# Edge-node pass of a four-layer graph stack: both wide additions from POOL to DVE, a second x3 buffer, another order of steps

## What was changed

In the edge-node pass only: the step add3 on POOL (x3 + a4 rows into n_x3b) is gone, and sum3 on DVE adds the a4 rows to n_u3 in place after its own addition. The edge form of add0 on POOL is gone, and part0 on DVE builds n_u0 in three operations instead of two in outr[0]. x3 alternates between n_x3 and n_x3b, so apply3 waits for readers two units back. load_a4 waits for u3_ready. POOL keeps only put. PLAN["edge_nodes"] has other shifts and positions. Code for the pass over all nodes keeps its operations.

```diff
--- before.py
+++ after.py
@@ -200,11 +200,12 @@
         "copy0": (3, 17.93), "second": (8, 19.2), "root": (1, 19.33),
     },
     "edge_nodes": {
-        "relu1": (6, 1), "turn_n": (5, 2), "apply3": (5, 3), "hidden0": (6, 4), "apply4": (7, 5), "part0": (2, 6),
-        "turn3": (5, 7), "sum2": (4, 8), "second": (6, 9), "relu0": (6, 10), "copy_n": (5, 11), "sum1": (3, 12),
-        "add3": (6, 13), "turn0": (2, 14), "stats1": (2, 15), "load_a1": (3, 16), "sum3": (6, 17), "load_n1": (5, 18),
-        "load": (2, 19), "add0": (2, 20), "copy3": (5, 21), "hidden1": (5, 22), "load_a2": (3, 23), "copy0": (2, 24),
-        "load_a4": (5, 25), "root": (0, 27), "put": (7, 29), "scale": (0, 30), "product0": (2, 31),
+        "apply3": (5, 0.89), "product0": (2, 1.06), "copy_n": (5, 1.44), "relu1": (6, 3.22), "turn3": (4, 3.26),
+        "second": (5, 3.42), "part0": (2, 4.32), "load_a4": (8, 4.56), "hidden0": (4, 7.93), "sum2": (4, 8.91),
+        "sum1": (3, 9.1), "apply4": (7, 9.51), "sum3": (6, 10.55), "copy3": (5, 10.87), "turn0": (1, 11.4),
+        "load": (3, 11.9), "load_a2": (5, 12.49), "load_a1": (4, 13.38), "relu0": (5, 13.5), "turn_n": (3, 14.03),
+        "root": (2, 14.48), "load_n1": (6, 15.45), "stats1": (2, 15.63), "scale": (2, 15.9), "hidden1": (4, 16.47),
+        "put": (6, 17.47), "copy0": (2, 17.51),
     },
 }
 
@@ -1387,6 +1388,10 @@
             def tiles(self, u):
                 return tiles_in(u) if self.edges else UT
 
+            def x3(self, u):
+
+                return n_x3b if self.edges and u.parity else n_x3
+
             def span(self, ap, u):
 
                 start = 0 if first(u.no) else (u.no - 1) * UE + FIRST_NODES
@@ -1428,7 +1433,7 @@
 
                 def load_a4(u):
                     nt = self.tiles(u)
-                    need(sp, Q("x3b_ready"), u.done - 1)
+                    need(sp, Q("u3_ready"), u.done - 1)
                     hold(sp, S)
                     sp.dma_start(uh[:, 0:nt, :], rows(tabs["a4"], u)).then_inc(Q("a4_in"), 16)
 
@@ -1450,25 +1455,11 @@
                 Q = self.Q
 
                 def add0(u):
-                    nt = self.tiles(u)
                     need(pool, Q("u0_turned"), u.done - 1)
                     need(pool, Q("n1_stats"), u.done - 1)
                     pool.wait_ge(Q("x_in"), u.done * 16)
-                    if self.edges:
-                        pool.wait_ge(Q("u0_part"), u.done)
-                        pool.tensor_tensor(n_u0[:, 0:nt, :], outr[0][:, 0:nt, :], n_xin[:, 0:nt, :], ALU.add
-                                           ).then_inc(Q("u0_ready"), 1)
-                    else:
-                        pool.tensor_tensor(n_u0[:, :, :], n_xin[:, :, :], over(c3_row), ALU.add
-                                           ).then_inc(Q("u0_ready"), 1)
-
-                def add3(u):
-                    nt = self.tiles(u)
-                    need(pool, Q("u3_ready"), u.done - 1)
-                    pool.wait_ge(Q("a4_in"), u.done * 16)
-                    pool.wait_ge(Q("x3_done"), u.done)
-                    pool.tensor_tensor(n_x3b[:, 0:nt, :], n_x3[:, 0:nt, :], uh[:, 0:nt, :], ALU.add
-                                       ).then_inc(Q("x3b_ready"), 1)
+                    pool.tensor_tensor(n_u0[:, :, :], n_xin[:, :, :], over(c3_row), ALU.add
+                                       ).then_inc(Q("u0_ready"), 1)
 
                 def put(u):
                     nt = self.tiles(u)
@@ -1490,7 +1481,9 @@
                             in_offset=bass.IndirectOffsetOnAxis(ap=column(dst_idx, u.no * DT + j), axis=0)
                         ).then_inc(Q("dst_in", u.parity), 16)
 
-                return {"dst_gather": dst_gather, "add3": add3, "add0": add0, "put": put}
+                if self.edges:
+                    return {"put": put}
+                return {"dst_gather": dst_gather, "add0": add0}
 
             def pe_steps(self, pe):
                 Q = self.Q
@@ -1511,7 +1504,7 @@
                     else:
                         need(pe, Q("u3_ready"), u.done - 1)
                     pe.wait_ge(Q("x3_done"), u.done)
-                    turn_over(pe, psB0, n_x3, nt).then_inc(Q("x3_turned"), 1)
+                    turn_over(pe, psB0, self.x3(u), nt).then_inc(Q("x3_turned"), 1)
 
                 def turn_n(u):
 
@@ -1588,9 +1581,10 @@
                     self.apply(act, u, 3, "apply4", n_u3, n_out, "out_done", self.tiles(u))
 
                 def apply3(u):
-                    need(act, Q("x3_turned"), u.done - 1)
-                    need(act, Q("x3b_ready" if self.edges else "u3_ready"), u.done - 1)
-                    self.apply(act, u, 2, "apply3", n_u2, n_x3, "x3_done", self.tiles(u))
+                    free = u.done - (2 if self.edges else 1)
+                    need(act, Q("x3_turned"), free)
+                    need(act, Q("u3_ready"), free)
+                    self.apply(act, u, 2, "apply3", n_u2, self.x3(u), "x3_done", self.tiles(u))
 
                 def copy3(u):
                     nt = self.tiles(u)
@@ -1666,12 +1660,17 @@
                     nt = self.tiles(u)
                     need(dve, Q("out_done"), u.done - 1)
                     self.scaled(dve, u, "sum3")
+                    dve.wait_ge(Q("sage_done"), u.done)
                     if self.edges:
-                        dve.wait_ge(Q("x3b_ready"), u.done)
-                    dve.wait_ge(Q("sage_done"), u.done)
-                    dve.tensor_tensor(n_u3[:, 0:nt, :], tiles(self.psS, nt),
-                                      (n_x3b if self.edges else n_x3)[:, 0:nt, :], ALU.add
-                                      ).then_inc(Q("u3_ready"), 1)
+                        dve.tensor_tensor(n_u3[:, 0:nt, :], tiles(self.psS, nt), self.x3(u)[:, 0:nt, :], ALU.add
+                                          ).then_inc(Q("u3_part"), 1)
+                        dve.wait_ge(Q("u3_part"), u.done)
+                        dve.wait_ge(Q("a4_in"), u.done * 16)
+                        dve.tensor_tensor(n_u3[:, 0:nt, :], n_u3[:, 0:nt, :], uh[:, 0:nt, :], ALU.add
+                                          ).then_inc(Q("u3_ready"), 1)
+                    else:
+                        dve.tensor_tensor(n_u3[:, :, :], tiles(self.psS), n_x3[:, :, :], ALU.add
+                                          ).then_inc(Q("u3_ready"), 1)
                     dve.wait_ge(Q("u3_ready"), u.done)
                     self.stats(dve, u, 3, n_u3, nt)
 
@@ -1714,13 +1713,17 @@
 
                 def part0(u):
                     nt = self.tiles(u)
-                    need(dve, Q("u0_ready"), u.done - 1)
+                    need(dve, Q("u0_turned"), u.done - 1)
                     dve.wait_ge(Q("z3_in"), u.done * 16)
-                    dve.tensor_tensor(outr[0][:, 0:nt, :], raw[0][:, 0:nt, :], over(a3_row, nt), ALU.mult
+                    dve.tensor_tensor(n_u0[:, 0:nt, :], raw[0][:, 0:nt, :], over(a3_row, nt), ALU.mult
                                       ).then_inc(Q("z3_used"), 1)
                     dve.wait_ge(Q("z3_used"), u.done)
-                    dve.tensor_tensor(outr[0][:, 0:nt, :], outr[0][:, 0:nt, :], over(c3_row, nt), ALU.add
+                    dve.tensor_tensor(n_u0[:, 0:nt, :], n_u0[:, 0:nt, :], over(c3_row, nt), ALU.add
                                       ).then_inc(Q("u0_part"), 1)
+                    dve.wait_ge(Q("u0_part"), u.done)
+                    dve.wait_ge(Q("x_in"), u.done * 16)
+                    dve.tensor_tensor(n_u0[:, 0:nt, :], n_u0[:, 0:nt, :], n_xin[:, 0:nt, :], ALU.add
+                                      ).then_inc(Q("u0_ready"), 1)
 
                 return {"sum3": sum3, "sum2": sum2, "sum1": sum1, "stats1": stats1, "part0": part0,
                         "scale": scale}
```

## The program it belongs to

```python
x = _layernorm(x + _L0_gnn_ref(...))      # three graph convolutions with batch norm
x = _layernorm(x + _L1_gnn_ref(...))      # feat @ w_self.T + b_self + mean of neighbours (h[src] @ ...)
x = _layernorm(x + _L2_gnn_ref(...))      # four graph convolutions, then a layer norm
# _L3_gnn_ref: two sage layers
h = relu(x @ w_self1 + mean_agg(x) @ w_neigh1 + b1)     # 128 -> 256
h = h @ w_self2 + mean_agg(h) @ w_neigh2 + b2           # 256 -> 128
x = _layernorm(x + h)
```

## Where the time went without the edit

| | |
|---|---|
| time, median of three | 4971.87 us |
| profiled execution, its own time | 4952.51 us |
| its span | 4950.7 us |
| busy, whole span | DVE 3604.9, PE 3471.8, POOL 3034.8, ACT 2516.1 us |
| granted PE clock, mean | 0.837 |
| starts of the addition at L1470, first and last of 25 | 4423.0 and 4916.6 us |
| its busy time per call, min/median/max | 1283/2379/2597 ns |
| chain that ended last, 4640 to 4700 us | POOL L1478 21.1%, DMA of the a4 load 17.8%, DVE L1687 16.3%, ACT L1381 14.1%, issue 12.4%, POOL L1470 11.9%, DVE L1684 6.2% |

### Its profile

How to read it: one execution, slowest core, us unless ns; L and a number is a source line. 1 busy time by engine, 2 the same in 40 slices (tenths; PEclk the granted TensorE clock), 3 DMA queues, 4 the chain that set the end, 5 groups by cost and what they waited for, 6 DMA issues and landing times. The chain is left out here.

```text
span 4950.7 us, 65888 instructions
## 1 busy us (share of the span) xinstructions
PE 3471.8 (70%) x18160; PEld 2559.8 (52%) x18160; DVE 3604.9 (73%) x6675; ACT 2516.1 (51%) x5632; POOL 3034.8 (61%) x2734
## 2 busy tenths in 40 slices
PE   0884543444436778888888887777889999758875
PEld 0331443333335556766665666655665666535654
DVE  7885454545559988997887879998985444559884
ACT  0000553545534457886776775456874444425554
POOL 0772757758756546665776767887765444116665
PEclk9997665656667789998888988888999999969997
DMA  3330333434434444553443443335653333135552
GB/s 123 103 103 21 102 95 109 127 98 128 127 122 162 159 152 154 179 169 114 137 137 118 132 135 99 111 110 172 218 187 117 109 107 105 58 120 176 176 174 80
DMA packets 238505, 634.34 MB, mean 128 GB/s; under 512 B 60749, under 2 KB 91306, under 8 KB 237409
## 3 DMA queue, kind: packets, MB, share of 16 engines
q1 hardware_dynamic: 152920, 477.53, 27.4%
q0 software_dynamic: 81536, 152.95, 11.3%
q10 hardware_dynamic: 3856, 1.64, 0.1%
HBM read 374.85 MB, written 258.59 MB: 128 GB/s over the span
## 5 line engine op out<-in xcount | busy, mean ns | idle before, releaser
L963 POOL DMA_INDIRECT raw<-tab_z,slot_idx x588 | 675.6, 1149 | 286.0 <-issue 173.3
L850 DVE BATCH_NORM_STATS2 n_st<-n_u 128x6 f32<-128x256 f32 x1960 | 693.2, 418 | 66.5 <-POOL n_u L1462 51.3
L963 POOL DMA_INDIRECT raw<-tab_g,slot_idx x588 | 577.3, 982 | 196.6 <-issue 180.4
L1462 POOL TENSOR_TENSOR n_u<-n_xin,c_row 128x1024 f32<-128x1024 f32 x98 | 232.4, 2371 | 501.6 <-PE wide L909 401.5
L915 PE MATMUL wide<-w_L_gnn_W,agg 128*128 128x128 f32 x2352 | 403.0, 342 | 160.7 <-DVE agg L1290 153.7
L915 PEld LDWEIGHTS wide<-w_L_gnn_W,agg 128*128 128x128 f32 x2352 | 388.6, 256 | 205.2 <-DVE agg L1290 153.9
L1556 PEld LDWEIGHTS wide<-ws,n_hT 128*128 128x128 f32 x3136 | 441.2, 229 | 81.2 <-issue 81.2
L1545 PE MATMUL wide<-n_x3T,ws 128*128 128x512 f32 x784 | 430.4, 681 | 63.2 <-ACT n_x3T L1603 43.7
L963 POOL DMA_INDIRECT raw<-tab_a,slot_idx x392 | 394.1, 1005 | 115.6 <-issue 113.3
L1290 DVE TENSOR_TENSOR_SCAN agg<-same,agg,wide 128x1024 f32<-128x1024 f32 (+1 forms) x192 | 440.7, 2295 | 30.4 <-PE wide L1101 17.7
L1556 PE MATMUL wide<-ws,n_hT 128*128 128x128 f32 x3136 | 459.9, 316 | 0.0
(11 more groups left out here) (256 smaller groups left out, 8466.2 us busy)
## 6 DMA issues: line engine op xcount, KB each, us to landing
xinh<-xs_x SPq DMA_DIRECT2D x120, 512.0 KB, 5.2
n_xin<-in_x_dram SPq DMA_DIRECT2D x98, 512.0 KB
out_dram<-n_out SPq DMA_DIRECT2D x98, 512.0 KB
tab_z<-outr SPq DMA_DIRECT2D x72, 512.0 KB
xs_x<-xnew SPq DMA_DIRECT2D x72, 512.0 KB, 4.7
tab_a<-outr SPq DMA_DIRECT2D x72, 512.0 KB, 2.8
tab_g<-outr SPq DMA_DIRECT2D x72, 512.0 KB, 3.0
xinh<-tab_a SPq DMA_DIRECT2D x48, 512.0 KB, 3.8
```

Of the source, the lines that this page charges most:

```text
L850: return dve.bn_stats(st[:, pair, :], src[:, j:j + 2, :].rearrange("p t f -> p f t"))
L963: pool.indirect_dma_start(out=raw[p][:, j, :], out_offset=None, in_=self.table, in_offset=bass.IndirectOffsetOnAxis(ap=column(self.idx, u. ...
L1462: pool.tensor_tensor(n_u0[:, :, :], n_xin[:, :, :], over(c3_row), ALU.add).then_inc(Q("u0_ready"), 1)
```

## On the chip

The changed kernel takes 4890.8 us (median of four runs, 4889.97 to 4897.61), the kernel before in the same comparison 4971.34 us. The pass itself begins at 4367 us, not from about 4400 on.

A forecast was written before the change was run, and what follows sets the result against it. A loop of waits through POOL, ACT, DVE and the a4 load bound the last pass; afterwards DVE would. Period 20.4 to 18.2 us over 24 units gives 52 us; 4972 less 50 is 4922 us, range 4900 to 4946.

The forecast's parts named there:

- POOL's additions stretch the DVE operation beside them, and that time comes back: Last pass, DVE: without POOL's additions, the 32-column operation gives back 1.9 us and the addition at L1687 2.0 us.
- DVE's work falls from 18.3 to 16.9 us a unit: Last pass, DVE: 18.3 us busy a unit, less 3.9 coming back, plus 2.5 for two more additions, gives 16.9.
- the sum: DVE's time a unit in the last pass: 18.3 - 3.9 + 2.5 = 16.9 us busy, with idle about 18.2.
- The a4 load waits for DVE alone, which takes the loop apart: Last pass: POOL keeps eight puts of about 1.3 us, a4 load needs only DVE, x3 has two buffers; DVE then bounds.
- the loop: Last pass: waits round put and add3 on POOL, apply3 on ACT, sum2 on DVE, a4 load; add3 starts 20.27 us apart.
- Of DVE's 2.0 us of idle time a unit 1.3 stay, and the period falls by 2.1 to 2.2 us: Last pass: 1.3 us idle stays (root wait, loads, semaphores); period 20.4 to 18.2 us, times 24 units, 52 us.
- Fill and drain stay the same: Last pass, its two ends: the pipeline's fill and drain stay about the same.
- PE leaves only 2 us for the order to lose: Last pass: PE needs 16.3 us a unit, fits under about 18.2, leaving only 2 us for the new order to lose.
- The other side: DVE's slow operations come from the puts or the DMA traffic, and the kernel takes 5010 us: Last pass, rival: puts or DMA traffic stay, so DVE needs 22.1 us a unit, about 5010 us; chance of slower 0.03.

## Afterwards

### Why the prediction was right in its direction and too small in its size

The kernel went from 4971.34 to 4890.8 us, ratio 0.9847 (0.983 to 0.9863); the prediction was 4922 us, 4900 to 4946. **The main cause of the gain is that the pass over edge nodes is no longer held by waits between DVE, POOL and SyncE's list of loads; it got 69 us shorter (583.4 to 514.0 us between two traces; DVE's idle time in it fell from 145.0 to 97.4 us, its work from 438.4 to 416.6), and of that 26 to 30 us come from moving both additions to DVE, with the second x3 buffer, once the a4 load is placed to suit, 21 to 25 us from loading the z3 and x rows ahead of a1 and n1, and 17 us from the rest of the new order.** The parts, each from a run that had it alone or added it last:

| kernel | pass, us | DVE busy | DVE idle | step |
|---|---|---|---|---|
| before (two traces) | 583.4, 580.8 | 438.4, 440.6 | 145.0, 140.2 | |
| both additions on DVE, old order | 670.4 | 419.4 | 251.0 | +88 |
| the same, a4 load one body later | 556.0 | 418.2 | 137.8 | -114, together -26 |
| the same, z3 and x loads ahead of a1 and n1 | 531.1 | 417.2 | 113.9 | -25 |
| the whole change | 514.0 | 416.6 | 97.4 | -17 |

In this order of steps the first 26 us are for the most part less work on DVE (20 us), and the 25 and 17 almost all less waiting. The load order alone, with both additions on POOL, gives 21 us (560.8, with DVE busy 427.4), and the two additions on DVE on top of it, with the a4 load later (531.1), another 30, of which 10 are DVE's work. So these two parts add up nearly as if each stood alone. No run has the second x3 buffer without the move, or the a4 load later with the additions on POOL, so their own shares are not known.

*POOL's additions stretch the DVE operation beside them, and that time comes back.* Right. In the trace after, the 32-column operation has a median of 0.196 us instead of 2.07, and the addition of the a2 rows takes 1.23 us instead of 3.25. One more POOL addition on scratch tiles, which nobody waits for, made the changed kernel 1.18 us a unit slower (4929.7 us), and DVE's work in the pass longer by 31 us. The DVE operation then ends 0.05 us (32 columns) or 1.08 us (a wide addition) after POOL's addition does, as if it had only then begun. The Trainium skill, page "SBUF — State Buffer", section "SBUF: two separate sides", says that a port pair is shared by GpSimd and VectorE and is "an **exclusive lock**, not a bandwidth split", for VectorE operations with two SBUF inputs among others. By that rule the traces agree: the reciprocal with one input kept its 0.35 us beside the same addition, the two-input operation behind it took 1.48 us instead of 0.20. But the size was too large. Both lengths were priced as if every unit had them; over the whole pass the 32-column operation took 1.40 us on average before and the addition of the a2 rows 2.34. Apart from its two new additions, which took 60.2 us, DVE's work fell by 82 us, 3.3 us a unit and not 3.9.

*DVE's work falls from 18.3 to 16.9 us a unit.* Right within 0.3 us for the middle of the pass: 235.25 of 250 us busy at 17.65 us a unit is 16.6. Over all 24 units it was smaller, from 382.0 to 361.8 us of work or 0.8 us a unit, where the sum had 1.4.

*The a4 load waits for DVE alone, which takes the loop apart.* In the changed kernel the chain of waits no longer runs through additions on POOL, but not for this reason. The step was counted as a freedom and makes a chain of its own, and the shift in PLAN that undoes it had no term. Moved to DVE, the addition frees the a4 buffer only at the end of sum3, and SyncE works off its list in order, so a1, n1, x and z3 loads stood behind it: with the old order DVE waited 7 us a unit for z3 rows and the kernel took 5048.7 us, ratio 1.0171. The new order puts the a4 load a body later against the x, z3, a1 and n1 loads. With that shift alone added, the old order and the additions on DVE took 4937.8 us, ratio 0.9944, and the move is a gain. The Trainium skill, page "DMA: Bandwidth & Descriptors", section "Anatomy of one DMA — SWDGE (gpsimd) path", says that DMA engines do not wait on semaphores and that such a wait happens on the issuing sequencer before dispatch. The trace with the old order agrees for SyncE's list: five loads go out within 2.7 us as soon as the first may.

*Of DVE's 2.0 us of idle time a unit 1.3 stay, and the period falls by 2.1 to 2.2 us.* This step failed, and it is the main one. The period fell by 2.45 us, from 20.10 to 17.65 (20.4 to 18.2 were forecast), 58.9 us over 24 units against 52. The idle time was read in the middle of the pass; over all 24 units it fell from 100.4 to 61.7 us, 4.2 to 2.6 us a unit, 1.6 less and not 0.7. The waits for loads were taken as something that stays in part, but behind the first unit the wait for z3 rows fell from 38.3 us to 3.4. The order of the loads had no term in the sum. With the z3 and x loads ahead of a1 and n1 as the only edit the kernel before took 4937.7 us (ratio 0.9956), and 21 us of the pass went. That the fall of the period was forecast within 0.3 us is in part luck: DVE's work fell by 0.6 us a unit less than the sum had it, its idle time by 0.9 us more.

*Fill and drain stay the same.* This step failed too. The fill fell from 76.1 to 60.9 us, the drain rose from 24.9 to 29.6. In the fill before, DVE waited for z3 rows in each unit behind the first (1.5, 3.9, 4.7 and 3.7 us), because these loads queue behind a1 loads; with the z3 and x loads ahead of a1 and n1 as the only edit the fill took 67.1 us. After the change one wait of 3.4 us is left. The drain is longer because the last units wait for the puts of the unit before (7.4 and 9.9 us ahead of apply4), and these end 11.2 us behind the last sum3 instead of 6.3. Net 10.5 us more gain than in the sum.

*PE leaves only 2 us for the order to lose.* Nothing was lost there. In the window from 4450 to 4700 us PE was busy 217.2 us instead of 200.9, and its granted clock was 1.00, 2.4 GHz throughout, instead of 0.92. Over the whole pass the same 2156 matmuls kept PE busy 395.2 us instead of 418.3, 15.8 us a unit, at a mean granted clock of 0.92 instead of 0.85. How much of the last 17 us of the gain is due to the clock no run shows.

*The other side: DVE's slow operations come from the puts or the DMA traffic, and the kernel takes 5010 us.* It did not happen: the eight puts a unit stayed and the DMA engines' busy share in the middle of the pass rose from 0.51 to 0.59, yet the 32-column operation took 0.20 us at most in all its 29 calls and the addition of the a2 rows 1.25. The true danger was another: either half of the change, as it was tried, is slower than before without the other, 5048.7 us with the new operations alone and 5240.2 us with the new order alone and the additions put into POOL's list ahead of the puts.

The remainder: 6.9 us from the period and 10.5 from fill and drain raise the 52 of the sum to the 69 of the traces. The other 11 us of the 80 measured lie outside the pass as far as the traces show, in stages that are the same in both kernels and end anywhere from 4367 to 4386 us in ten traces. No step of the prediction speaks of them, and with the pass's 69 us alone the time would have been about 4902, just above the low end of the range. What in the rest of the new order gives the last 17 us is left open.

### What to carry to other kernels

When an operation moves to another engine, ask first which buffers it frees and when it frees them now: a load that has to wait for it holds back every load behind it in the same list, and one position or one shift in that list was worth 25 and 114 us here. A wide elementwise addition on POOL isn't free because POOL is idle; DVE operations with two SBUF inputs paid for it here with more than half of its length. Work and idle time per unit are better read over the whole stage than in its middle: DVE's idle time before was 2.0 us a unit there and 4.2 over all 24 units. Fill and drain deserve a term of their own where a pass has only some 25 units: here they were 15% of the gain.

### What the runs showed of the hardware

- The stretch goes both ways, though the profile gives POOL's spans only roughly. POOL's addition of the x rows took 2.34 to 2.37 us with nothing in its way. In DVE's timeline before stands the operation that was under way when POOL's began at 4635.46:

```profile
4635.44 1.23 DVE L1684 TENSOR_TENSOR n_u<-n_u,n_rs 128x1024 f32<-128x1024 f32 x1 [0.15 <-ACT n_x L1381]
```

  POOL's then took 3.41 us, and the DVE addition behind it, at 4636.70, took 3.25. The three end at 4636.67, 4638.87 and 4639.95 us, as if each had run after the other.
- A DVE operation of 0.20 us loses nearly as much as a wide one, 2.07 us for 128x32 elements: what counts is what is left of POOL's addition.
- The stages ahead of the pass, the same code in all ten traces, took between 4367 and 4386 us, a spread of 0.4%, while the pass of the kernel before agreed within 3 us in its two traces.
